# One magnitude sum of a ternary layer a unit earlier, and identity products in TensorE's last two pauses of a state-space mixer

## The chip, the cores and the metric

The kernel runs on all eight cores of one Trainium2 chip. Each core works by itself on its own copy of the data; nothing is exchanged between them. The metric is the device time in microseconds of the slowest core, so a stretch that is saved counts only where the core that ends last saves it.

A core has TensorE (PE; its weight loads are listed as PEld), VectorE (DVE), ScalarE (ACT), GpSimd (POOL) and the SyncE queue (SP) that issues most of the transfers. [...]

## The reference, cut to what matters

Four layers run one after the other, each with a residual and a layer norm. The change touches the end of the first and a preparation for the second.

```
x = layernorm(x + mixer(x))                # state-space mixer, 2 x 2048 tokens of 256 features
x = layernorm(x + ternary_ffn(x))          # three ternary weight matrices, 256 x 704
x = layernorm(x + linear_attention(x))     # causal linear attention with memories
x = layernorm(x + experts(x))              # 16 routed experts, one shared

# end of the mixer, for each chunk of 128 tokens
out = einsum('bld,ed->ble', yf * silu(z + z_bias), out_proj_w)

# the ternary layer
gamma = mean(abs(w))
q(w)  = clip(round(w / (gamma + EPS)), -1, 1)
```

## The kernel before, in words

A core takes one batch of 2048 tokens and one quarter of it as its own. The mixer goes over all 2048 tokens, in 16 chunks of 128 tokens. Its loop (`run`) goes through units `n`; four units (`s` = 0 to 3) make a chunk, so `UNITS` is 64, and the last chunk's units are n = 60 to 63. Each engine has a `body(i, m)` of its own that is written out in program order, and the engines meet only at semaphores: the order of the work is the order of the code.

The last chunk needs some more steps after unit 63. In a unit, the decayed scores of 16 heads are multiplied by x on TensorE (L368), copied by ScalarE and turned back by two transposes (L471) into `ps_diag`. VectorE adds half a chunk of that to `y` in four operations (`assemble`, L996). A whole chunk is then carried out over the next units:

- n % 4 = 0: TensorE waits for `assembled` and turns `y` by four transposes (L446) into `y_turn`; VectorE multiplies by the gate (L931, `yg`).
- ScalarE rounds `yg` (L645, `yg_hi`), GpSimd takes the rest (L820, `yg_lo`).
- n % 4 = 3: TensorE multiplies by the output weights, twelve products in three kinds (`product3`, L74 to L76) into `ps_misc`; VectorE adds the residual (`add_residual`, L976), and a unit or two later takes the row statistics (L949, L954).

For the last chunk these are n = 64, where `c == CHUNKS` for the first time, and n = 67. GpSimd's own large work in the mixer is the multiplication of `decay` by `cb` (L808).

The sums of the absolute values of the three ternary weight matrices are taken inside the mixer, from a half of `xbc` that is no longer used. They are loaded in the last quarter of the mixer (L253) and each is summed by one VectorE operation (L944, `SUMMED_AT`). After the loop TensorE adds them over the partitions (L582), and VectorE makes the limits for the next layer (L1002). A barrier of all engines ends the mixer. The ternary layer then begins with its loads, the layer-norm scales (L1027), eight transposes (L1089) and 20 identity products (`keep_busy`, L82), each of which stands as two MATMUL instructions in the trace.

Of the kernel before, what the change touches and what calls it, by code (L numbers as in the profile page):

```python
# [17 lines left out]
P = 128  # L18
CORES, BATCHES, QUARTERS = 8, 2, 4
TOKENS, D = 2048, 256  # L20
CHUNKS = TOKENS // P
# [8 lines left out]
UNITS = 4 * CHUNKS  # L30
# [14 lines left out]
def inside(i, per, k, end):  # L45

    return 0 <= per * i + k < end
# [23 lines left out]
def product3(nc, out, l_hi, l_lo, r_hi, r_lo, first, last):  # L71


    nc.tensor.matmul(out, l_hi, r_hi, start=first, stop=False)  # L74
    nc.tensor.matmul(out, l_hi, r_lo, start=False, stop=False)  # L75
    return nc.tensor.matmul(out, l_lo, r_hi, start=False, stop=last)  # L76


def keep_busy(nc, out, ident, count):

    for _ in range(count):
        nc.tensor.matmul(out, ident[:], ident[:], start=True, stop=True)  # L82
# [37 lines left out]
def mixer_phase(nc, ins, keep, scratch, u, ternary):  # L120
# [9 lines left out]
    with ExitStack() as ctx:  # L130
# [24 lines left out]
        ps_decay = b.ps("ps_decay", [P, 2, 512])  # L155
# [29 lines left out]
        ident, sum_masks, mov, stat = (keep[n] for n in ("ident", "sum_masks", "mov", "stat"))  # L185
# [25 lines left out]
        idle_half = xbc[:, :, 0:GROUP]  # L211
        PIECES = WEIGHT // GROUP
        magnitudes_of = [idle_half[:, k * PIECES:(k + 1) * PIECES] for k in range(3)]
        SUMMED_AT = (UNITS - 9, UNITS - 8, UNITS - 1)
        FIRST, AHEAD = -16, 18

        def tiles_at(n):
# [114 lines left out]
        def _(pe):  # L332
            def body(i, m):
                q, s = m // 4, m % 4
                n = 16 * i + m
                c = 4 * i + q
# [103 lines left out]
                        mm.then_inc(bt_done, 1)  # L440
                if inside(i, 4, q - 1, CHUNKS):
                    if s == 0:
                        pe.wait_ge(assembled, 8 * c)
                        pe.wait_ge(off_read, min(c + 1, CHUNKS))
                        for k in range(4):
                            mm = nc.tensor.transpose(y_turn[:, k * P:(k + 1) * P],  # L446
                                                     y[:, (q - 1) % 2].rearrange("t h p -> t (h p)")[:, k * P:(k + 1) * P], ident[:])
                        mm.then_inc(yt_done, 1)
                if inside(i, 4, q - 1, CHUNKS) and s == 3:
                    pe.wait_ge(yg_lo_ready, c)  # L450
                    if c == 1:
                        pe.wait_ge(wo_lo_ready, 1)

                    if inside(i, 4, q, CHUNKS):
                        pe.wait_ge(stage_read, n + 1)
                    if inside(i, 4, q + 1, CHUNKS):
                        pe.wait_ge(cb_ready, 2 * c + 4)
                    for k in range(4):
                        mm = product3(nc, ps_misc[:, 0:D], yg_hi[:, k, :], yg_lo[:, k, :],
                                      wo_hi[:, k, :], wo_lo[:, k, :], k == 0, k == 3)  # L460
                    mm.then_inc(out_done, 1)
# [114 lines left out]
            logs(0)  # L576
            pe.wait_ge(x_lo_ready, 1)
            run(pe, body)

            pe.wait_ge(gate_read, 4 * TILES)  # L580
# [255 lines left out]
        def _(v):  # L836
# [22 lines left out]
            def body(i, m):  # L859
# [73 lines left out]
                if inside(i, 4, q + 1, CHUNKS):  # L933
                    if s == 0:
# [4 lines left out]
                                                ALU.mult).then_inc(du_ready, 1)  # L939
                if n in SUMMED_AT:  # L940

                    k = SUMMED_AT.index(n)
                    v.wait_ge(ternary_in[k], 16)
# [1459 lines left out]
def build_program(nc, ins, out):  # L2403

    with ExitStack() as ctx:
        b = Buffers(nc, ctx, "all")
        u = b.sb("u", [P, CHUNKS, ROW])
        stored = nc.alloc_semaphore("out_stored")
        scratch = {"parts": nc.dram_tensor("parts_scratch", [H, CHUNKS, 3, P], BF16).ap()}
        ternary = {"limit": b.sb("limit", [P, 3]), "neg_limit": b.sb("neg_limit", [P, 3])}  # L2410
        with ExitStack() as mixer_ctx:
            keep = mixer_keep(nc, mixer_ctx)
            mixer_phase(nc, ins, keep, scratch, u, ternary)
        u_own = b.sb("u_own", [P, OWN, ROW])
        qkvo = {"wqkv_hi": b.sb("wqkv_hi", [P, KD, 3 * D], F32R), "wqkv_lo": b.sb("wqkv_lo", [P, KD, 3 * D], F32R),
                "w_hi": b.sb("wo_hi", [P, KD, D], F32R), "w_lo": b.sb("wo_lo", [P, KD, D], F32R), "ident": b.sb("ident", [P, P])}
        ffn_phase(nc, ins, u, ternary, qkvo)
        experts = expert_weights(nc, ctx)
        attention_phase(nc, ins, u, u_own, experts, qkvo)
        experts_phase(nc, ins, u_own, experts, qkvo["ident"], out, stored)  # L2420
# [18 lines left out]
```

## Time and profile before

| | us |
|---|---|
| median of 3 runs (730.88 to 748.21) | 731.45 |
| the profiled execution, its own time | 731.65 |
| its span, slowest core (core 4) | 729.9 |
| spans of the cores | 716.5 to 729.9 |
| mean granted TensorE clock, core 4 | 0.923 |

The span goes from a core's first to its last instruction. The time of the same execution is 1.75 us above the span of its slowest core. Since the cores don't wait for one another, the profile of each is read by itself; rows are of core 4 where nothing else is said. In the timeline a row merges equal instructions: its start, the time from the first one's start to the last one's end, and in brackets how long the engine was idle before it and what ended that.

### The profile page before, as it was taken

The page shows a single profiled execution, that of the slowest core. Times are in us where ns is not written, and L with a number is a line of the kernel's source. Part 1 is how long each engine was busy: PE and PEld are TensorE (multiplying, and loading weights), DVE is VectorE, ACT ScalarE, POOL GpSimd, SP SyncE. Part 2 cuts the span into 40 slices and gives each one's busy share as a digit, 9 for nine tenths or more (in the row PEclk, how much of TensorE's full clock was granted, in tenths as well). Part 3 has the DMA queues.
Part 4 walks back from the last instruction along what each step waited for, and adds up shares of the span by engine and source line. Part 5 has one row for each costly group of instructions (what it writes and reads, how often), then busy time and mean ns, then how long its engine had stood idle before and what let it go on. Part 6 is the DMA issues. An engine that isn't in the chain of part 4 may idle for free. (4 is left out here: it accounts for less than half of the span.)

```text
span 729.9 us, 15166 instructions; the slowest of 8 cores (716.5 to 729.9 us)
## 1 busy us (share of the span) xinstructions
PE 629.4 (86%) x5752; PEld 505.2 (69%) x5752; DVE 487.9 (67%) x1042; ACT 379.6 (52%) x659; POOL 333.7 (46%) x301
## 2 busy tenths in 40 slices
PE   5889999999999999989894599987997978689994
PEld 4767676666677766767663478876896766668883
DVE  2885878489754888443633688865998668655556
ACT  3693777878776778764431254423784501251320
POOL 3764857657554775665763300001643416222231
PEclk9996999999999999976867799997998989999998
DMA  8200100000000000040000500005241000000000
GB/s 250 94 20 5 36 13 13 14 10 10 13 14 14 13 15 14 6 143 13 15 18 1 192 0 1 1 1 165 87 131 32 2 2 0 3 2 0 1 1 29
DMA packets 32184, 25.47 MB, mean 35 GB/s; under 512 B 16248, under 2 KB 27828, under 8 KB 32112
## 3 DMA queue, kind: packets, MB, share of 16 engines
q1 hardware_dynamic: 30496, 22.90, 10.7%
q10 hardware_dynamic: 1616, 1.61, 0.7%
q8 instruction: 46, 0.75, 0.4%
q14 instruction: 26, 0.21, 0.1%
HBM read 23.18 MB, written 1.31 MB: 34 GB/s over the span
## 5 line engine op out<-in xcount | busy, mean ns | idle before, releaser
L808 POOL TENSOR_TENSOR mix_decay<-mix_decay,mix_cb 128x512 f32<-128x512 f32 x128 | 160.7, 1280 | 36.4 <-ACT mix_cb L667 21.6
L896 DVE SCALAR_TENSOR_TENSOR mix_xbc<-mix_ps_proj,keep_small,mix_xbc 128x512 f32<-128x512 f32 x144 | 107.7, 750 | 12.2 <-ACT mix_xbc L688 8.7
L619 ACT ACTIVATE mix_decay<-mix_ps_decay 128x1024 f32<-128x1024 f32 x64 | 65.8, 1028 | 45.7 <-PE mix_ps_decay L507 45.6
L74 PE MATMUL mix_ps_proj<-keep_x_hi,keep_w_hi 128*128 128x512 f32 x120 | 56.5, 471 | 7.7 <-DVE mix_xbc L896 4.3
L983 DVE TENSOR_TENSOR mix_state<-mix_state,mix_sums 128x256 f32<-128x256 f32 x32 | 28.5, 891 | 48.7 <-PE mix_ps_off L528 48.7
L368 PE MATMUL mix_ps_misc<-mix_decay,mix_x_blocks 128*32 128x128 f32 x1024 | 43.7, 291 | 14.3 <-POOL mix_decay L808 9.3
L688 ACT ACTIVATE mix_xbc<-mix_ps_proj,keep_small 128x512 f32<-128x512 f32 x48 | 37.4, 778 | 33.0 <-PE mix_ps_proj L76 33.0
L76 PE MATMUL mix_ps_proj<-keep_x_hi,keep_w_lo 128*128 128x512 f32 x120 | 49.4, 412 | 0.0
L2168 POOL TENSOR_TENSOR moe_h_lo<-moe_h,moe_h_hi 128x512 fp32r<-128x512 f32 (+1 forms) x20 | 22.3, 1124 | 59.2 <-ACT moe_h_hi L2144 59.2
L996 DVE TENSOR_TENSOR mix_y<-mix_y,mix_ps_diag 64x128 f32<-64x128 f32 x128 | 36.4, 284 | 19.3 <-PE mix_ps_diag L471 16.3
L75 PE MATMUL mix_ps_proj<-keep_x_lo,keep_w_hi 128*128 128x512 f32 x120 | 49.2, 410 | 0.0
L528 PE MATMUL mix_ps_off<-mix_state,mix_xbc 64*64 64x64 f32 x512 | 47.6, 240 | 0.0
L368 PEld LDWEIGHTS mix_ps_misc<-mix_decay,mix_x_blocks 128*32 128x32 f32 x1024 | 25.7, 113 | 31.2 <-issue 18.2
L528 PEld LDWEIGHTS mix_ps_off<-mix_state,mix_xbc 64*64 64x64 f32 x512 | 39.3, 150 | 7.7 <-issue 7.5
L507 PE MATMUL mix_ps_decay<-keep_mov,keep_stat 94*128 94x512 bf16 x128 | 41.6, 409 | 2.7 <-ACT mix_decay L619 2.7
L1421 POOL COPY sum_v_ones<-sum_before_own 128x16 f32<-128x16 f32 x12 | 5.1, 435 | 81.0 <-DMA sum_before_own<-before_own 78.8
L828 POOL TENSOR_TENSOR mix_d_over_dt<-mix_d_over_dt,keep_d_row 128x64 f32<-128x64 f32 x16 | 5.2, 323 | 72.9 <-DVE mix_d_over_dt L962 72.9
L74 PEld LDWEIGHTS mix_ps_proj<-keep_x_hi,keep_w_hi 128*128 128x128 f32 x120 | 23.7, 197 | 19.3 <-DVE mix_xbc L896 6.8
L641 ACT ACTIVATE mix_turned_y<-mix_ps_misc 128x256 f32<-128x256 f32 x64 | 24.4, 381 | 22.5 <-PE mix_ps_misc L368 21.5
L2134 ACT ACTIVATE moe_sil<-moe_ps_g 128x512 f32<-128x512 f32 x17 | 10.2, 599 | 49.5 <-PE moe_ps_g L76 49.5
L1413 POOL TENSOR_TENSOR experts_gu_lo<-sum_gu_raw,experts_gu_hi 128x512 fp32r<-128x512 f32 x17 | 24.2, 1424 | 24.8 <-ACT experts_d_hi L1383 24.8
L1155 ACT ACTIVATE ffn_sig<-ffn_ps_gate 128x512 f32<-128x512 f32 x24 | 14.4, 598 | 39.4 <-PE ffn_ps_up L1107 39.4
(447 smaller groups left out, 1884.7 us busy)
## 6 DMA issues: line engine op xcount, KB each, us to landing
sum_gu_raw<-w_gate_up SPq DMA_DIRECT2D x8, 512.0 KB, 3.7
keep_mov<-parts_scratch SPq DMA_DIRECT2D x192, 4.0 KB
all_u<-x_groups SPq DMA_DIRECT2D x4, 512.0 KB, 10.5
mix_xbc<-w_proj SPq DMA_DIRECT2D x4, 512.0 KB, 11.2
mix_x_res<-x SPq DMA_DIRECT2D x16, 128.0 KB, 2.1
sum_d_raw<-w_down SPq DMA_DIRECT2D x8, 256.0 KB, 4.0
keep_stat<-parts_scratch SPq DMA_DIRECT2D x96, 8.0 KB
mix_xbc<-w1T SPq DMA_DIRECT2D x1, 768.0 KB, 5.4
```

The costliest lines, as they stand in the source:

```text
L74: nc.tensor.matmul(out, l_hi, r_hi, start=first, stop=False)
L75: nc.tensor.matmul(out, l_hi, r_lo, start=False, stop=False)
L76: return nc.tensor.matmul(out, l_lo, r_hi, start=False, stop=last)
L368: mm = nc.tensor.matmul(stage[32 * k:32 * k + 32, t * P:(t + 1) * P], x_blocks[:, q % 2, h:h + 2].rearrange("z h b p -> z (h b p)"), decay ...
L507: mm = nc.tensor.matmul(ps_decay[:, t, :], stat[:, k, g, :], mov[:, k, g * 512:(g + 1) * 512], start=True, stop=True)
L528: mm = nc.tensor.matmul(out[:, cols], xbc[rows, 8 + k, toks], state[rows, k], start=True, stop=True)
L619: nc.scalar.activation(decay[:, unit % 2], ps_decay[:], ACT.Exp).then_inc(exp_done, 1)
L688: nc.scalar.activation(xbc[:, j, at:at + GROUP], projected, ACT.Identity, bias=conv_b[:, j:j + 1], scale=conv_w[:, j, 0:1]).then_inc(begun, 1)
L808: mm = nc.gpsimd.tensor_tensor(d4[:, t], d4[:, t], cb[:, sc % 2, g:g + 1, :].broadcast_to([P, 8, Q]), ALU.mult)
L896: mm = nc.vector.scalar_tensor_tensor(to, ps_proj[:, tile % 2], conv_w[:, j, 3 - d:4 - d], to, ALU.mult, ALU.add)
L983: nc.vector.tensor_tensor(st, st, el.broadcast_to([P, 4, 8, HP]), ALU.mult).then_inc(state_ready, 1)
L996: nc.vector.tensor_tensor(to, to, pairs[Q * a:Q * a + Q, :, a, blk, :], ALU.add).then_inc(assembled, 1)
```

## The change

`SUMMED_AT` gives the third sum to unit 62 instead of 63. In VectorE's `body` the sum stands behind `assemble` and ahead of the row statistics of the same unit. In unit 62 `assemble` is the first half of chunk 15; the second half comes at n = 64, so that the sum stood between the residual of chunk 14 (n = 63) and it.

On TensorE `keep_busy` adds nine identity products ahead of the wait for `assembled` at n = 64 and twelve ahead of the wait for `yg_lo` at n = 67. They write into `ps_decay`, which nothing reads any more, and wait for nothing.

```diff
@@ mixer_phase @@
-        SUMMED_AT = (UNITS - 9, UNITS - 8, UNITS - 1)
+        SUMMED_AT = (UNITS - 9, UNITS - 8, UNITS - 2)
...
                 if inside(i, 4, q - 1, CHUNKS):
                     if s == 0:
+                        if c == CHUNKS:
+                            keep_busy(nc, ps_decay[:, 0, 0:P], ident, 9)
                         pe.wait_ge(assembled, 8 * c)
...
                 if inside(i, 4, q - 1, CHUNKS) and s == 3:
+                    if c == CHUNKS:
+                        keep_busy(nc, ps_decay[:, 0, 0:P], ident, 12)
                     pe.wait_ge(yg_lo_ready, c)
```

VectorE's queue at the end of the mixer, from the statistics of chunk 12 (`mix_bn`) to the gate product of chunk 15 (`mix_yg`), before:

```order
L949 BN_STATS mix_bn<-all_u 128x6
L996 TENSOR_TENSOR mix_y<-mix_y,mix_ps_diag 64x16x8 x4
L953 COPY mix_bn_copy<-mix_bn 128x1
L954 BN_AGGR all_u<-mix_bn 128x2
L976 TENSOR_TENSOR all_u<-mix_ps_misc,mix_x_res 128x256
L944 TENSOR_REDUCE mix_mags<-mix_xbc 128x1
L996 TENSOR_TENSOR mix_y<-mix_y,mix_ps_diag 64x16x8 x4
L931 TENSOR_TENSOR mix_yg<-mix_ps_off,mix_gate 128x512
```

The same piece of VectorE's queue with the change (lines are four further down there):

```order
L953 BN_STATS mix_bn<-all_u 128x6
L1000 TENSOR_TENSOR mix_y<-mix_y,mix_ps_diag 64x16x8 x4
L948 TENSOR_REDUCE mix_mags<-mix_xbc 128x1
L957 COPY mix_bn_copy<-mix_bn 128x1
L958 BN_AGGR all_u<-mix_bn 128x2
L980 TENSOR_TENSOR all_u<-mix_ps_misc,mix_x_res 128x256
L1000 TENSOR_TENSOR mix_y<-mix_y,mix_ps_diag 64x16x8 x4
L935 TENSOR_TENSOR mix_yg<-mix_ps_off,mix_gate 128x512
```

The sum has moved from behind the residual of chunk 14 to ahead of it, and the second `assemble` follows the residual directly.

TensorE's queue from the last output product of chunk 14 to the first ones of chunk 15, before:

```order
L76 MATMUL mix_ps_misc<-keep_wo_hi,mix_yg_lo 128x256
L471 MATMUL mix_ps_diag<-keep_ident,mix_turned_y 128x128 x2
L446 MATMUL mix_ps_off<-keep_ident,mix_y 128x128 x4
L74 MATMUL mix_ps_misc<-keep_wo_hi,mix_yg_hi 128x256
L75 MATMUL mix_ps_misc<-keep_wo_lo,mix_yg_hi 128x256
```

With the change:

```order
L76 MATMUL mix_ps_misc<-keep_wo_hi,mix_yg_lo 128x256
L475 MATMUL mix_ps_diag<-keep_ident,mix_turned_y 128x128 x2
L82 MATMUL mix_ps_decay<-keep_ident 128x128 x9
L448 MATMUL mix_ps_off<-keep_ident,mix_y 128x128 x4
L82 MATMUL mix_ps_decay<-keep_ident 128x128 x12
L74 MATMUL mix_ps_misc<-keep_wo_hi,mix_yg_hi 128x256
L75 MATMUL mix_ps_misc<-keep_wo_lo,mix_yg_hi 128x256
```

The identity products stand on either side of the transposes of `y`; nothing else on TensorE has moved.

## Rows read from the trace of the kernel before

**Rows 1.** Spans and mean granted clocks of four cores

```profile
core 0: 716.5 us, clock 0.945
...
core 2: 729.1 us, clock 0.928
...
core 4: 729.9 us, clock 0.923
...
core 6: 727.9 us, clock 0.929
```

**Rows 2.** Timeline of core 4, from the last transposes into ps_diag to the last residual

```profile
389.07 0.38 PE L471 MATMUL mix_ps_diag<-keep_ident,mix_turned_y 128*128 128x128 f32 x2
389.27 0.42 DVE L976 TENSOR_TENSOR all_u<-mix_ps_misc,mix_x_res 128x256 f32<-128x256 f32 x1 [4.68 <-PE mix_ps_misc L76]
389.61 1.74 DVE L944 TENSOR_REDUCE mix_mags<-mix_xbc 128x1 f32<-128x1536 f32 x1
391.27 1.23 DVE L996 TENSOR_TENSOR mix_y<-mix_y,mix_ps_diag 64x128 f32<-64x128 f32 x4
...
392.55 1.11 PE L446 MATMUL mix_ps_off<-keep_ident,mix_y 128*128 128x128 f32 x4 [3.10 <-DVE mix_y L996]
393.76 0.69 DVE L931 TENSOR_TENSOR mix_yg<-mix_ps_off,mix_gate 128x512 f32<-128x512 f32 x1 [1.26 <-issue]
...
396.51 0.58 PE L74 MATMUL mix_ps_misc<-keep_wo_hi,mix_yg_hi 128*128 128x256 f32 x1 [2.84 <-POOL mix_yg_lo L820]
...
399.48 0.42 DVE L976 TENSOR_TENSOR all_u<-mix_ps_misc,mix_x_res 128x256 f32<-128x256 f32 x1 [4.42 <-PE mix_ps_misc L76]
```

**Rows 3.** Core 4, the same operations of the chunk before (PE, DVE, PE)

```profile
380.64 0.66 PE L446 MATMUL mix_ps_off<-keep_ident,mix_y 128*128 128x128 f32 x4 [0.90 <-DVE mix_y L996]
...
381.39 0.69 DVE L931 TENSOR_TENSOR mix_yg<-mix_ps_off,mix_gate 128x512 f32<-128x512 f32 x1 [0.81 <-issue]
...
387.56 0.38 PE L74 MATMUL mix_ps_misc<-keep_wo_hi,mix_yg_hi 128*128 128x256 f32 x1 [0.59 <-POOL mix_yg_lo L820]
```

**Rows 4.** Core 4: stretch, length, busy PE PEld DVE ACT POOL (instructions), PEclk, DMA

```profile
387.50:389.40 1.90, 1.84 (x14) 1.66 (x14) 0.13 (x1) 0.00 (x0) 0.00 (x0) 1.00 0.00 0
389.50:391.90 2.40, 0.00 (x0) 0.00 (x0) 2.34 (x5) 0.00 (x0) 0.00 (x0) 1.00 0.01 3
392.50:393.80 1.30, 1.11 (x4) 0.71 (x4) 0.04 (x1) 0.00 (x0) 0.00 (x0) 0.50 0.00 0
406.10:409.00 2.90, 2.87 (x14) 2.90 (x15) 0.00 (x0) 0.89 (x1) 0.00 (x0) 0.50 1.00 372
409.00:413.00 4.00, 4.00 (x36) 3.85 (x35) 2.38 (x2) 0.76 (x2) 0.15 (x1) 1.00 1.08 367
```

**Rows 5.** Core 4, five identity products at half clock; then forty: min/median/max ns

```profile
407.86 1.28 PE L82 MATMUL ffn_ps_out<-all_ident 128*128 128x128 f32 x5
...
L82 PE MATMUL ffn_ps_out<-all_ident x40: 274/275/422, 407.9 to 412.8; 128*128 128x128 f32 x40
```

**Rows 6.** Core 2, the last transposes into ps_diag and those of y

```profile
387.98 0.63 PE L471 MATMUL mix_ps_diag<-keep_ident,mix_turned_y 128*128 128x128 f32 x2
...
391.50 0.66 PE L446 MATMUL mix_ps_off<-keep_ident,mix_y 128*128 128x128 f32 x4 [2.89 <-DVE mix_y L996]
```

**Rows 7.** Core 6, stretches with columns as in rows 4

```profile
385.20:388.50 3.30, 3.30 (x14) 2.92 (x14) 0.36 (x2) 0.00 (x0) 0.00 (x0) 0.50 0.00 0
388.50:391.40 2.90, 0.03 (x1) 0.00 (x0) 2.77 (x6) 0.00 (x0) 0.00 (x0) 0.50 0.01 3
```

**Rows 8.** Core 4, an earlier magnitude sum and GpSimd's multiplications beside it

```profile
361.79 1.74 DVE L944 TENSOR_REDUCE mix_mags<-mix_xbc 128x1 f32<-128x1536 f32 x1
...
362.13 2.50 POOL L808 TENSOR_TENSOR mix_decay<-mix_decay,mix_cb 128x512 f32<-128x512 f32 x2
```

**Rows 9.** Cores 0 and 2, the limits are made (DVE, at the mixer's end)

```profile
391.94 0.15 DVE L1002 TENSOR_SCALAR all_neg_limit<-mix_ps_proj 128x3 f32<-128x3 f32 x1
...
399.09 0.15 DVE L1002 TENSOR_SCALAR all_neg_limit<-mix_ps_proj 128x3 f32<-128x3 f32 x1
```

## The prediction

> **What bounds the kernel now.** I read the cores first, since the slowest one is the time and each runs alone. Core 4 ends last at 729.9 us, core 2 at 729.1, core 6 at 727.9; core 0 is done at 716.5 [rows 1]. So a gain has to reach cores 4, 2 and 6 together.
>
> The edit touches one place, so I went to the timeline of core 4 around it. After unit 63 nothing of the mixer is left to overlap: the last chunk goes through one engine after another. TensorE's transposes into `ps_diag` start at 389.07, the residual of chunk 14 at 389.27, the magnitude sum takes VectorE from 389.61 for 1.74 us, and the second `assemble` starts at 391.27. TensorE sits idle 3.10 us until that is done, turns `y` at 392.55, idles 2.84 us more, starts the output products at 396.51, and the last residual follows at 399.48 [rows 2]. Each step here is on the path that ends the mixer: a microsecond less is a microsecond earlier for the barrier and all behind it.
>
> Then the clock. It is 1.00 from 387.5 to 389.4 and during the idle time, and 0.50 from 392.5 on [rows 4]. The chunk before shows the same steps at the full clock: transposes of `y` to gate product 0.75 us (380.64 to 381.39) against 1.21 now (392.55 to 393.76), and output products to residual 1.71 us (387.56 to 389.27) against 2.97 (396.51 to 399.48) [rows 2, 3]. The tail runs its TensorE work at half speed after idling.
>
> **The moved sum.** In unit 62 it stands ahead of chunk 14's residual, where VectorE has been idle for 4.68 us [rows 2]. It needs 1.74, its matrix was loaded long before (the other two sums, of loads issued with it, are taken seven units earlier), and behind it are only two small statistics operations that nobody waits for until the mixer ends. So it costs nothing there; without that cover it would cost its 1.74. At its old place the second `assemble` can start when the sum starts now, 389.61 instead of 391.27: 1.66 us. What is late next is TensorE's transposes into `ps_diag`, started at 389.07 and over 0.38 us later, at 389.45 [rows 2], so the 1.66 isn't cut short. `assemble` to the transposes of `y` stays 392.55 - 391.27 = 1.28, which would put them at 389.61 + 1.28 = 390.89.
>
> Could the sum slow GpSimd, whose multiplications TensorE waits for in units 62 and 63? Beside an earlier sum (361.79 for 1.74) two of them begin at 362.13 and take 2.50 together, and the sum takes its usual 1.74 [rows 8]. No slowing in either, so I take 0; the other bound is that they queue up for the whole sum, 1.74. [...]
>
> **The nine identity products.** Each is two instructions. At the full clock 36 instructions, nearly all of them such, go through in 4.00 us of 409.0 to 413.0 [rows 4]: 0.111 each. At half speed five take 1.28, the single one 0.42, so they start (1.28 - 0.42) / 4 = 0.215 apart [rows 5]. Eighteen cost 18 x 0.111 = 2.00 us at full, 18 x 0.215 = 3.87 at half. On core 4 they begin behind the two transposes, at about 389.07 + 2 x 0.11 = 389.29, at the full clock, and end at 391.29. The transposes of `y` are queued behind them and could have gone at 390.89: they are 0.40 late, and still 1.26 before the present 392.55.
>
> **The twelve.** They begin behind four transposes, 391.29 + 4 x 0.11 = 391.73, and need 24 x 0.111 = 2.66: until 394.39. The gate product comes 0.75 after the transposes, at 392.04, if the clock holds, and the output products follow 396.51 - 393.76 = 2.75 later [rows 2, 3], at 394.79. So the twelve fit, with 0.40 to spare; at half speed they would need 5.16 and hold the products up.
>
> **Does the clock hold?** Before it fell on core 4 TensorE had done nothing from 389.5 to 391.9 [rows 4]. With the change TensorE is occupied without a gap over 0.4 us from 387.5 until the products. Stretches like that keep 1.00 in the trace: 409.0 to 413.0 is mostly identity products [rows 4]. I take it as full to the end: transposes 1.21 - 0.75 = 0.46, products 2.97 - 1.71 = 1.26.
>
> **Sum on core 4:** 1.66 (sum moved) - 0.40 (nine outlast the pause) + 0.46 + 1.26 (clock) = 2.98 us. The products start at 394.79, the residual 1.71 later at 396.50.
>
> **Core 2** comes in at half speed: its `ps_diag` transposes take 0.63 at 387.98 where core 4's take 0.38, and by 391.50 its transposes of `y` take 0.66, at full speed [rows 6]. So the clock rises in its pause. The identity products start at 387.98 + 2 x 0.215 = 388.41; all at full they end at 390.4, all at half at 392.3. On core 4 the clock rose at 409.0, behind 2.9 us of unbroken work [rows 4], and core 2's products are such work; I take two instructions at half, an end near 390.6, 0.9 ahead of 391.50. Its transposes gain nothing, the products 1.26: 2.2 in all. Its bounds are 391.50 - 390.4 + 1.26 = 2.4, all at full, and a loss as in the second rival. **Core 6** is at 0.50 from 385.2 to 388.5, TensorE busy throughout, and stays there when it stops [rows 7]. The identity products carry on that busy stretch; I take a third of the eighteen at half, then full: 6 x 0.215 + 12 x 0.111 = 2.6 us from about 388.3, an end at 390.9. Its transposes of `y` now start some 2.9 us after it stops [rows 7], about 391.4, so they are 0.5 earlier, at the full clock 0.46 shorter, and the products 1.26: also 2.2.
>
> New spans: core 4 729.9 - 3.0 = 726.9, core 2 729.1 - 2.2 = 726.9, core 6 725.7. The slowest falls by 3.0. The profiled execution's time is 731.65, 1.75 above its span, which gives 728.7; the median of the runs is 731.45, 0.2 lower, which gives **728.5 us**.
>
> **What follows the mixer** is not touched, but varies. From the limits to the end core 0 needs 716.5 - 391.9 = 324.6 us and core 2 729.1 - 399.1 = 330.0 [rows 1, 9], for the same work. A mixer that ends 2 to 3 us earlier gets another draw from that. Its new ends on cores 4, 2 and 6 are about 397; core 2's value is already the long end, so I expect at most 1.5 to come back and at most 1.5 to be won: 727.0 to 730.2 is the forecast's own range. The identity products can't carry the clock into the next layer, whose TensorE work starts at 406.1, 6.6 us after the last residual, at 0.50 [rows 2, 4]; I count nothing there.
>
> **Rivals.**
> - *The later stages take it back.* The layers behind run on another phase of clock and transfers, and one of eight cores draws a long tail. For it: 5.4 us between cores for equal work [rows 1, 9]. Against: it needs over 1.7 more than core 2's 330.0. About 731.4.
> - *The clock isn't held or regained, and the filler is in the way* (the slower side). On core 6, at half speed in both pauses, the first eighteen end at 388.3 + 3.87 = 392.2, 0.75 after the present 391.4; transposes 0.85, twenty-four more 5.16, so the products start at 398.2 instead of 395.4: 2.8 late. It decides once more than about half of the eighteen run at half speed and the following twenty-four too. For it: core 6's clock did not rise after 3.3 busy microseconds [rows 7]. Against: core 4's rose after 2.9 [rows 4]. If it holds on the slowest core: 731.45 + 2.8 = 734.2.
> - *Only the moved sum pays.* The clock falls before the last products all the same; 1.25 to 1.7 are left: 730.1.
> - *The sum gets in GpSimd's way* in unit 62: 2.98 - 1.74 = 1.2 gained, 730.2. Against: [rows 8].
> - *The tail falls well too*, below 727.0: about 726.4.
>
> **Chances:** forecast (727.0 to 730.2) 0.60; taken back 0.17; filler in the way 0.06; only the sum 0.08; GpSimd 0.03; below 727.0 0.06. The range 726.6 to 731.9 leaves out the slower side and the edges of two others, under 0.2. A measurement of this kernel tells about 2% (14.6 us) from no change; no case comes near that, and what is left is a mechanism that I don't see: faster 0.01, within 2% 0.98, slower 0.01.
>
> **What would show it.** In the profile of the changed kernel: the sum directly behind the first `assemble` of chunk 15, the same idle time less 1.74 ahead of chunk 14's residual, and the second `assemble` 0.35 behind that; identity products of 0.27 with the transposes of `y` about 0.1 behind the last of them; twelve output products at 0.28 instead of 0.41 on every slow core; residual to residual 7.2 us instead of 10.2 on core 4. Wrong would be products at 0.41, or a gap of nothing between the twelve and the products, which would mean that the filler sets their start; and a mixer that ends 2 to 3 us earlier with spans that don't, which would be the tail.

## The result, and the profile after

Both kernels were run in turn, 19 times each. The median of the changed kernel is 731.14 us (728.95 to 776.29), that of the kernel before 736.11 us (730.88 to 757.21). The ratio is 0.9958, with a 95% interval of 0.9938 to 0.9979, which is 3.1 us of 731 (1.5 to 4.5). Executions in which one die ran disturbed are in these two medians but left out of every ratio and mean span here, so that the 5.0 us between the medians are not the gain. The change is faster by 0.4%, well within the 2% bound.

The cores first. In the profiled execution (730.24 us) core 6 ends last, where it was core 4 [rows 1]; core 4 is now the first to end:

```profile
core 0: 721.4 us, clock 0.946
...
core 2: 724.3 us, clock 0.942
...
core 4: 713.9 us, clock 0.950
...
core 6: 728.5 us, clock 0.935
```

The timeline of core 6, from the moved sum to the limits, answers to [rows 2, 3]:

```profile
378.76 4.94 POOL L812 TENSOR_TENSOR mix_decay<-mix_decay,mix_cb 128x512 f32<-128x512 f32 x4
...
381.24 1.75 DVE L948 TENSOR_REDUCE mix_mags<-mix_xbc 128x1 f32<-128x1536 f32 x1
...
387.65 0.63 PE L475 MATMUL mix_ps_diag<-keep_ident,mix_turned_y 128*128 128x128 f32 x2
...
387.89 0.42 DVE L980 TENSOR_TENSOR all_u<-mix_ps_misc,mix_x_res 128x256 f32<-128x256 f32 x1 [4.74 <-PE mix_ps_misc L76]
388.07 2.38 PE L82 MATMUL mix_ps_decay<-keep_ident 128*128 128x128 f32 x18
388.32 1.24 DVE L1000 TENSOR_TENSOR mix_y<-mix_y,mix_ps_diag 64x128 f32<-64x128 f32 x4
...
390.29 0.60 PE L448 MATMUL mix_ps_off<-keep_ident,mix_y 128*128 128x128 f32 x4
...
390.72 2.84 PE L82 MATMUL mix_ps_decay<-keep_ident 128*128 128x128 f32 x24
...
393.73 0.39 PE L74 MATMUL mix_ps_misc<-keep_wo_hi,mix_yg_hi 128*128 128x256 f32 x1 [0.17 <-POOL mix_yg_lo L824]
...
395.45 0.42 DVE L980 TENSOR_TENSOR all_u<-mix_ps_misc,mix_x_res 128x256 f32<-128x256 f32 x1 [3.17 <-PE mix_ps_misc L76]
...
396.58 0.15 DVE L1006 TENSOR_SCALAR all_neg_limit<-mix_ps_proj 128x3 f32<-128x3 f32 x1
```

The sum (L948) runs in VectorE's idle time, beside GpSimd's multiplications, four of which take 4.94 us. The second `assemble` (L1000) starts 0.43 us behind the residual, where the sum used to stand. The eighteen instructions of the nine identity products start at 388.07 and the transposes of `y` (L448) follow them at 390.29, although `assemble` was over at 389.56. The twelve products of the second pause end at 393.56, before the output products begin at 393.73; these lead to the residual in 1.72 us instead of 2.97 [rows 2]. From the transposes into `ps_diag` to the residual it is 7.80 us; on core 4 before it was 10.41 [rows 2].

The clock of core 6, columns as in [rows 4]. PEclk is the granted clock as a share of the full one: 0.50 or 1.00 in the rows of [rows 4], and a mean such as 0.91 where it changes within the stretch:

```profile
385.00:388.00 3.00, 3.00 (x14) 3.00 (x15) 0.11 (x1) 0.00 (x0) 0.00 (x0) 0.51 0.00 0
388.10:390.20 2.10, 2.10 (x19) 2.10 (x19) 1.36 (x5) 0.00 (x0) 0.00 (x0) 0.91 0.02 4
390.30:393.60 3.30, 3.27 (x30) 3.08 (x28) 1.27 (x4) 0.63 (x1) 1.19 (x1) 1.00 0.00 0
393.70:395.30 1.60, 1.57 (x14) 1.57 (x14) 0.00 (x0) 0.00 (x0) 0.00 (x0) 1.00 0.00 0
```

It comes in at half (0.51), rises within the nine (0.91 over them) and stays at 1.00 to the last product. In the first profile it stood at 0.50 over the same pause [rows 7]. The clock at which a core comes in shows in the two transposes into `ps_diag`: 0.63 us at half, 0.38 at full.

Behind the mixer something else shows. Core 6's wait for the first ternary weights, and its three ternary loads (kind, size, time from issue to landing):

```profile
410.43 1.02 DVE L1199 TENSOR_SCALAR ffn_below<-ffn_w_raw,all_neg_limit 128x1536 f32<-128x1536 f32 x1 [8.48 <-DMA ffn_w_raw<-w1T]
```

```profile
ffn_w_raw<-w2T ACTq DMA_DIRECT2D x1, 768.0 KB, 6.5
ffn_w_raw<-w1T SPq DMA_DIRECT2D x1, 768.0 KB, 11.8
ffn_w_raw<-w3T ACTq DMA_DIRECT2D x1, 768.0 KB, 14.9
```

VectorE waits 8.48 us for w1T, which lands 11.8 us after its issue; w2T, not needed for another 4 us, lands after 6.5. Core 6 is the worst case: over the eight cores of this profile w1T lands 6.9 to 11.8 us after its issue, 8.4 in the mean, and on every core behind w2T. On the other cores of this execution the comparison with w1T starts 8.9 to 13.0 us behind the limits, on core 6 13.8; before it was 8.7 to 10.5.

To compare kernels with so much drawn behind the mixer, I use two numbers: the **stretch** from the last transposes into `ps_diag` to the limits (mean of the eight cores of a profile), and the ratio. Two more times are counted from the limits: **first h** is the start of VectorE's first multiplication of the ternary layer's products (`ffn_h`, L1225), and **limits to end** is the rest of the core's span. Identity products that only keep TensorE busy are called **filler**. Before, the stretch is 11.1 us on cores that turn `y` at the full clock and 11.6 on the others, mean 11.3; after, 8.7 to 9.3, mean 8.95.

### The profile page after: what moved, and what is told of

Read it like the earlier page. It is cut to its first block and busy times, and to the rows that moved or that the text cites. A ratio compares the mean times of both kernels' runs of the same rounds, so it can differ in the third digit from the quotient of the medians.

```text
span 728.5 us, 15250 instructions; the slowest of 8 cores (713.9 to 728.5 us)
## 1 busy us (share of the span) xinstructions
PE 627.9 (86%) x5794; PEld 504.5 (69%) x5794; DVE 486.5 (67%) x1042; ACT 379.9 (52%) x659; POOL 334.3 (46%) x301
## 5 line engine op out<-in xcount | busy, mean ns | idle before, releaser
L812 POOL TENSOR_TENSOR mix_decay<-mix_decay,mix_cb 128x512 f32<-128x512 f32 x128 | 160.5, 1279 | 32.4 <-ACT mix_cb L671 19.1
L900 DVE SCALAR_TENSOR_TENSOR mix_xbc<-mix_ps_proj,keep_small,mix_xbc 128x512 f32<-128x512 f32 x144 | 107.6, 750 | 11.9 <-ACT mix_xbc L692 8.4
L1000 DVE TENSOR_TENSOR mix_y<-mix_y,mix_ps_diag 64x128 f32<-64x128 f32 x128 | 36.4, 284 | 21.7 <-PE mix_ps_diag L475 18.7
L2172 POOL TENSOR_TENSOR moe_h_lo<-moe_h,moe_h_hi 128x512 fp32r<-128x512 f32 (+1 forms) x20 | 22.3, 1124 | 59.2 <-ACT moe_h_hi L2148 59.2
L532 PE MATMUL mix_ps_off<-mix_state,mix_xbc 64*64 64x64 f32 x512 | 45.0, 231 | 0.0
L532 PEld LDWEIGHTS mix_ps_off<-mix_state,mix_xbc 64*64 64x64 f32 x512 | 36.9, 142 | 7.3 <-issue 7.0
L645 ACT ACTIVATE mix_turned_y<-mix_ps_misc 128x256 f32<-128x256 f32 x64 | 24.4, 382 | 24.1 <-PE mix_ps_misc L368 23.1
## 6 DMA issues: line engine op xcount, KB each, us to landing
all_u<-x_groups SPq DMA_DIRECT2D x4, 512.0 KB, 10.5
mix_xbc<-w_proj SPq DMA_DIRECT2D x4, 512.0 KB, 11.4
```

Source lines behind the costliest of these rows:

```text
L532: mm = nc.tensor.matmul(out[:, cols], xbc[rows, 8 + k, toks], state[rows, k], start=True, stop=True)
L812: mm = nc.gpsimd.tensor_tensor(d4[:, t], d4[:, t], cb[:, sc % 2, g:g + 1, :].broadcast_to([P, 8, Q]), ALU.mult)
L900: mm = nc.vector.scalar_tensor_tensor(to, ps_proj[:, tile % 2], conv_w[:, j, 3 - d:4 - d], to, ALU.mult, ALU.add)
L1000: nc.vector.tensor_tensor(to, to, pairs[Q * a:Q * a + Q, :, a, blk, :], ALU.add).then_inc(assembled, 1)
```

## The experiments

**Before and after once more, and each part alone.** All four on one chip. The parts alone are:

```diff
 # the sum alone: no keep_busy lines, and
-        SUMMED_AT = (UNITS - 9, UNITS - 8, UNITS - 1)
+        SUMMED_AT = (UNITS - 9, UNITS - 8, UNITS - 2)
 # the filler alone: both keep_busy lines, and SUMMED_AT as before
```

> The kernel before, unchanged, run as a kernel of its own so that the spans and stages of all eight cores can be read in more than one execution. Theory A (the change saves what it saves at the mixer's end, and the rest of the program takes an equal time): last transposes into ps_diag to the limits takes 10.9 to 11.5 us on every core, as in the first profile; ratio to before 1.000. Theory B (what follows the mixer is drawn anew in each execution and decides the slowest core): limits to end spreads again by 5 us or more between cores, and not always on the same cores. Both can hold; if the spread is under 2 us, B falls.

Measured: ratio 0.9994 (0.9938 to 1.0050). Stretch 11.1 or 11.6 on every core, mean 11.4. Limits to end is 324.3 to 333.6, a spread of 9.3 us for equal work, and the last core is another one in most executions. Theory B holds, and so does A's statement of the stretch.

> The whole change once more, on the chip of the other three. Theory A: last transposes into ps_diag to the limits 8.9 us on every core, 2.1 to 3.0 less than before, and the time falls by the same, ratio 0.996. Theory B: the same stretch is shorter by the same, but the wait for the first ternary weights (w1T) differs by up to 4 us between cores and decides which core ends last, so that single executions differ by more than 3 us around the ratio.

Measured: ratio 0.9976 (0.9936 to 1.0016), stretch 8.8 to 9.5, mean 9.1. The last two cores are 3 (330.5 from a tail of 335.4, w1T 11.9 us behind the limits) and 0. The mechanism repeats on each core; the ratio overlaps the first and by itself would not tell a gain.

> Only the third sum is moved, no identity products. Theory A: the second assemble starts 1.66 us earlier against the last transposes into ps_diag, everything behind it too; the output products still run at half clock (0.41 each), or at full in part where the shorter pause lets the clock stand. Stretch to the limits 9.2 to 9.8 us, ratio 0.998 (-1.7 us). Rival (only the filler matters, since the sum's place is hidden): stretch unchanged at 10.9 or more, ratio 1.000.

Measured: ratio 0.9952 (0.9913 to 0.9990); stretch 9.55 on five cores and 10.00 on three, 1.56 less than before in each kind. Core 2's timeline, and its clock in the output products:

```profile
388.21 0.63 PE L471 MATMUL mix_ps_diag<-keep_ident,mix_turned_y 128*128 128x128 f32 x2
388.45 0.43 DVE L976 TENSOR_TENSOR all_u<-mix_ps_misc,mix_x_res 128x256 f32<-128x256 f32 x1 [4.72 <-PE mix_ps_misc L76]
388.88 1.24 DVE L996 TENSOR_TENSOR mix_y<-mix_y,mix_ps_diag 64x128 f32<-64x128 f32 x4
...
390.17 0.66 PE L446 MATMUL mix_ps_off<-keep_ident,mix_y 128*128 128x128 f32 x4 [1.33 <-DVE mix_y L996]
...
393.67 0.58 PE L74 MATMUL mix_ps_misc<-keep_wo_hi,mix_yg_hi 128*128 128x256 f32 x1 [2.84 <-POOL mix_yg_lo L820]
...
396.64 0.43 DVE L976 TENSOR_TENSOR all_u<-mix_ps_misc,mix_x_res 128x256 f32<-128x256 f32 x1 [4.41 <-PE mix_ps_misc L76]
```

```profile
394.00:397.00 3.00, 2.82 (x14) 2.73 (x13) 0.36 (x1) 0.00 (x0) 0.00 (x0) 0.50 0.00 0
```

The shorter pause (1.33) does nothing for the products: they need 2.97 us at 0.50. The move is worth 1.56, not 1.66: `assemble` starts 0.43 behind the residual, 0.09 later than the sum did. That is 0.04 behind the end of the transposes into `ps_diag`, which take 0.63 here and 0.38 on a core at the full clock; these are probably what it waits for.

> Only the identity products, the sum stays in unit 63. Theory A: the pause is 3.1 us here, so the nine (2.0 at full clock, up to 2.4 with a rise within) end ahead of the assemble and delay nothing; products at 0.28 instead of 0.41, stretch to the limits 0.46 + 1.26 = 1.7 us shorter than before at most, 1.3 where the transposes of y had the full clock already; ratio 0.998. Rival (the filler costs what the clock gives back): stretch as before within 0.5 us, ratio 1.000.

Measured: ratio 0.9977 (0.9938 to 1.0017); stretch 9.8 on all cores, 1.3 and 1.75 less than before. Core 2:

```profile
385.92 2.17 PE L82 MATMUL mix_ps_decay<-keep_ident 128*128 128x128 f32 x18
...
387.90 1.23 DVE L1000 TENSOR_TENSOR mix_y<-mix_y,mix_ps_diag 64x128 f32<-64x128 f32 x4
...
389.19 0.66 PE L448 MATMUL mix_ps_off<-keep_ident,mix_y 128*128 128x128 f32 x4 [1.09 <-DVE mix_y L1000]
...
392.69 0.38 PE L74 MATMUL mix_ps_misc<-keep_wo_hi,mix_yg_hi 128*128 128x256 f32 x1 [0.17 <-POOL mix_yg_lo L824]
```

The eighteen instructions are over at 388.09, `assemble` at 389.13, and the transposes go 0.06 later: nothing is delayed. The parts alone save 1.6 and 1.5; together they save 2.3, so by these sums 0.8 is what the nine cost once the sum is out of the pause.

**More and less filler.** In the line for the first and the second pause:

```diff
-keep_busy(nc, ps_decay[:, 0, 0:P], ident, 9)     # second pause: 12
+keep_busy(nc, ps_decay[:, 0, 0:P], ident, 18)    # b2_double: 18 and 24
+keep_busy(nc, ps_decay[:, 0, 0:P], ident, 5)     # b2_five_twelve: 5 and 12
                                                  # b3_nine_only: 9 and 0; b3_twelve_only: 0 and 12
```

> 18 and 24 identity products instead of 9 and 12, the rest as in the changed kernel. Theory A (the filler sits on the path once it outlasts the pause, at 0.11 us for an instruction): transposes of y 18 x 0.11 = 2.0 us later, output products another 24 x 0.11 - 0.4 = 2.3 later, stretch from the last transposes into ps_diag to the limits 9.05 + 4.3 = 13.3 us, 2 more than before. Rival (TensorE's filler runs beside the waits and costs nothing): 9.1 us again. Ratio to before by theory A 1.001 to 1.004, though the draw of the stages behind blurs it.

Measured: ratio 1.0035 (1.0005 to 1.0064), stretch 12.9 to 13.8, mean 13.4. Core 2:

```profile
387.77 4.19 PE L82 MATMUL mix_ps_decay<-keep_ident 128*128 128x128 f32 x36
387.99 1.24 DVE L1000 TENSOR_TENSOR mix_y<-mix_y,mix_ps_diag 64x128 f32<-64x128 f32 x4
...
391.80 0.60 PE L448 MATMUL mix_ps_off<-keep_ident,mix_y 128*128 128x128 f32 x4
...
392.24 5.52 PE L82 MATMUL mix_ps_decay<-keep_ident 128*128 128x128 f32 x48
...
397.52 0.37 PE L74 MATMUL mix_ps_misc<-keep_wo_hi,mix_yg_hi 128*128 128x256 f32 x1
```

`assemble` ends at 389.23 and the transposes wait for the filler until 391.80; the products wait for the second lot until 397.52. The filler is on the path: 42 instructions more lengthen the stretch by 4.4 us, 0.11 each, as theory A has it.

> Five identity products instead of nine in the first pause, twelve in the second. Theory A (nine outlast the first pause, five don't): five end by 0.45 + 10 x 0.11 to 0.16 = 1.6 to 2.0 us behind the last transposes into ps_diag, the assemble lets the transposes of y go at 1.85; stretch 8.3 to 8.5 us if the clock still holds, 0.6 less than with nine. Rival (five are too few for the clock): products at 0.41, stretch near 9.6 as with the moved sum alone.

Measured: ratio 0.9978 (0.9952 to 1.0004), stretch 8.2 to 8.6, mean 8.4. Core 2:

```profile
385.43 1.49 PE L82 MATMUL mix_ps_decay<-keep_ident 128*128 128x128 f32 x10
385.68 1.24 DVE L1000 TENSOR_TENSOR mix_y<-mix_y,mix_ps_diag 64x128 f32<-64x128 f32 x4
...
386.97 0.66 PE L448 MATMUL mix_ps_off<-keep_ident,mix_y 128*128 128x128 f32 x4
...
387.47 2.84 PE L82 MATMUL mix_ps_decay<-keep_ident 128*128 128x128 f32 x24
...
390.48 0.39 PE L74 MATMUL mix_ps_misc<-keep_wo_hi,mix_yg_hi 128*128 128x256 f32 x1 [0.17 <-POOL mix_yg_lo L824]
```

Five end at 386.92, at the same time as `assemble`, the transposes go at once, and the products still run at the full clock (390.48 to 392.20). Four identity products fewer save 0.6 to 0.8 us of stretch, most of what nine cost: on four cores the transposes of `y` go unhindered, on the other four, where the filler runs at half speed for longer (1.93 us for its ten instructions on core 0 against 1.49 on core 2), they are still 0.2 to 0.4 late. A gain in time isn't shown, since the ratio is that of nine (0.9976 in the repeat).

> The sum moved, nine identity products in the first pause, none in the second. The question is which pause needs filling for the output products to run at the full clock. [...] Rival (the first pause alone decides): products at 0.28, stretch 9.05.

Measured, in one profiled execution: stretch 8.9 to 9.3, products at 0.28 on six cores of eight. On cores 2 and 6 the clock fell between the products. Core 2, from the last transposes into `ps_diag`:

```profile
386.93 0.38 PE L475 MATMUL mix_ps_diag<-keep_ident,mix_turned_y 128*128 128x128 f32 x2
...
387.47 1.23 DVE L1000 TENSOR_TENSOR mix_y<-mix_y,mix_ps_diag 64x128 f32<-64x128 f32 x4
...
389.15 0.60 PE L448 MATMUL mix_ps_off<-keep_ident,mix_y 128*128 128x128 f32 x4
...
392.60 0.39 PE L74 MATMUL mix_ps_misc<-keep_wo_hi,mix_yg_hi 128*128 128x256 f32 x1 [2.84 <-POOL mix_yg_lo L824]
...
393.06 0.29 PE L74 MATMUL mix_ps_misc<-keep_wo_hi,mix_yg_hi 128*128 128x256 f32 x1
...
394.22 0.41 PE L74 MATMUL mix_ps_misc<-keep_wo_hi,mix_yg_hi 128*128 128x256 f32 x1
```

The clock of core 2 from its transposes into `ps_diag` to those of `y`, in the second pause, and in the products up to 393.1 and behind that:

```profile
386.90:389.10 2.20, 2.20 (x22) 2.20 (x21) 1.47 (x5) 0.00 (x0) 0.00 (x0) 1.00 0.01 4
389.80:392.50 2.70, 0.00 (x0) 0.00 (x0) 1.27 (x4) 0.63 (x1) 1.22 (x1) 1.00 0.00 0
392.60:393.10 0.50, 0.50 (x4) 0.50 (x5) 0.00 (x0) 0.00 (x0) 0.00 (x0) 1.00 0.00 0
393.20:395.00 1.80, 1.80 (x12) 1.80 (x10) 0.00 (x0) 0.00 (x0) 0.00 (x0) 0.50 0.00 0
```

Six cores go by the rival; on two the products slow down from the fourth or fifth on, and take 2.5 us in all against 1.7 on the six. The second pause is 2.84 us on all eight, so its length alone doesn't decide. The two on which the clock fell are the two that came in at the full clock (0.38 for the transposes into `ps_diag`, where the six take 0.63). Their `assemble` starts 0.54 behind those transposes.

> The sum moved, nothing in the first pause, twelve identity products in the second. Theory A: the first pause is only 1.4 us with the sum moved; cores that enter at full clock keep it and lose nothing: stretch 8.2 to 8.4 us and products at 0.28. Cores that enter at half have nothing to raise the clock until the twelve, which then start at half (0.215 apart) and end 24 x 0.215 = 5.2 us behind the transposes instead of 3.5 needed: up to 1.7 us late, stretch 9 to 10.

Measured, in one profiled execution: stretch 8.2 to 8.3 on five cores, 9.2 to 9.4 on three. Core 1 of the first kind, core 0 of the second:

```profile
384.65 0.66 PE L448 MATMUL mix_ps_off<-keep_ident,mix_y 128*128 128x128 f32 x4 [1.33 <-DVE mix_y L1000]
...
385.15 2.84 PE L82 MATMUL mix_ps_decay<-keep_ident 128*128 128x128 f32 x24
```

```profile
386.07 1.12 PE L448 MATMUL mix_ps_off<-keep_ident,mix_y 128*128 128x128 f32 x4 [1.33 <-DVE mix_y L1000]
...
386.98 3.78 PE L82 MATMUL mix_ps_decay<-keep_ident 128*128 128x128 f32 x24
```

Each lot alone gets the full clock for most cores. Seven of the eight cores come in at half speed here, cores 0 and 1 among them. On three of the seven the clock hasn't risen by the transposes of `y`: these take 1.12 us against 0.66, and the second lot takes 3.78 against 2.84 and then holds up the products. With five in the first pause no core shows this.

**The wait behind the limits.** The second and third ternary loads go from ScalarE's queue to SyncE's, behind the first:

```diff
+            sp.dma_start(w_raw[:, 1].rearrange("p (k c) -> p k c", k=KD), ins["w2T"].rearrange("(k p) c -> p k c", p=P))\
+                .then_inc(w_in[1], 16)
+            sp.dma_start(w_raw[:, 2].rearrange("p (f c) -> p f c", f=FT), ins["w3T"].rearrange("(f p) c -> p f c", p=P))\
+                .then_inc(w_in[2], 16)
-            act.dma_start(w_raw[:, 1].rearrange("p (k c) -> p k c", k=KD), ins["w2T"].rearrange("(k p) c -> p k c", p=P))\
-                .then_inc(w_in[1], 16)
-            act.dma_start(w_raw[:, 2].rearrange("p (f c) -> p f c", f=FT), ins["w3T"].rearrange("(f p) c -> p f c", p=P))\
-                .then_inc(w_in[2], 16)
 # b2_sp_order_10 and b3_best also (b3_best with five in the first pause):
-            keep_busy(nc, ps_out[:, 0, 0:P], ident, 20)
+            keep_busy(nc, ps_out[:, 0, 0:P], ident, 10)
```

> The changed kernel with the three ternary weight loads on SyncE's queue in the order of use, instead of the first on SyncE's and the second and third on ScalarE's queue at the same moment. Theory B (the wait for the first weights, 8.5 to 13.9 us behind the limits, sets the start of the ternary layer and differs by core because several loads share the memory): the first weights land near 6 us behind the limits on every core, first h earlier by 1 to 3 us, spread between cores smaller; ratio to before 0.992 to 0.995. Rival (that start is set by the twenty identity products and VectorE's chain, not by the load): first h unchanged at 21 to 23 us.

Measured: ratio 0.9935 (0.9906 to 0.9963). w1T is used 6.3 to 8.4 us behind the limits (mean 7.4, 10.4 in the first profile after), first h at 18.4 to 20.8 (mean 19.4 against 23.1). The run with five and twelve, on the same chip, has 9.6 and 22.3, and its mean span is 722.4 us (11 executions) against 719.5 here (10). So theory B holds for the start of the ternary layer. That the loads share the memory, which it takes for the reason, isn't shown: w1T lands 5.3 us after its issue with the others behind it in its queue and 8.4 with them on another, and what they share can't be read from that. But although w1T now differs by only 2.0 us between cores, limits to end still goes from 323.0 to 332.5, as wide as in the kernel before. The edit also takes two issues off ScalarE's queue and puts the four loads for the next layer (wqT to woT) behind all three; what these do by themselves wasn't run.

> As the run before, and ten identity products instead of twenty at the start of the ternary layer, because with earlier weights the twenty (5.2 us, over 12.4 us behind the limits) could be what is late next. Theory B: first ternary product at 10 to 11 us behind the limits instead of 12.5, first h up to 2 us earlier than with twenty. Rival: the clock falls back to half for the first ternary products and takes back as much, first h equal or later.

Measured: ratio 0.9904 (0.9871 to 0.9937); first h at 17.9 to 20.2, mean 19.1, hardly earlier than with twenty. The two intervals overlap, so that ten are better than twenty isn't shown. Core 4's loads and its comparison with w1T:

```profile
ffn_w_raw<-w1T SPq DMA_DIRECT2D x1, 768.0 KB, 4.4
ffn_w_raw<-w2T SPq DMA_DIRECT2D x1, 768.0 KB, 5.9
ffn_w_raw<-w3T SPq DMA_DIRECT2D x1, 768.0 KB, 10.3
```

```profile
398.52 1.02 DVE L1199 TENSOR_SCALAR ffn_below<-ffn_w_raw,all_neg_limit 128x1536 f32<-128x1536 f32 x1 [1.12 <-DMA ffn_w_raw<-w1T]
```

> Five and twelve identity products at the mixer's end, the three ternary loads in the order of use on one queue, ten identity products at the start of the ternary layer. If the parts add up: stretch 8.4 us, first weights 6.5 to 8.5 us behind the limits, first h 19 us behind them, ratio 0.9895 to before, 0.001 below the same with nine. Rival (the filler's 0.7 us is drawn away behind the mixer): ratio 0.9904 again.

Measured: 727.19 us median, ratio 0.9910 (0.9880 to 0.9939), stretch 8.3, w1T at 7.6, first h at 19.3. It is faster than the kernel before and doesn't differ from the same with nine. Its interval ends where that of the change begins (0.9939 and 0.9938), and the two were not timed on one chip, so that it is faster than the changed kernel isn't shown. That 0.7 us of stretch brings time on top isn't shown.

## Why the prediction was right or wrong, point by point

- **The moved sum:** forecast 1.66. `assemble` started 2.20 us behind the transposes into `ps_diag` on core 4 before; on cores that come in at the full clock it now starts 0.54 behind them (`b3_nine_only`), which is the 1.66. On cores that come in at half it is 2.24 to 0.67, and the stretch gains 1.56: the transposes named as "late next" take longer there. In the profile after all eight cores came in at half. The sum is hidden in unit 62 as said, and GpSimd isn't slowed: the four multiplications around it take 4.94 us, or 1.24 each, where two beside the earlier sum took 2.50 [rows 8] and all 128 of the mixer take 1.28 in the mean. So the rival in which the sum gets in GpSimd's way falls; its 1.74, for multiplications that queue up behind the sum, was an estimate that no run shows.
- **The nine:** late by 0.40 forecast. On cores at the full clock that is what the runs show: the transposes of `y` start 2.22 us behind those into `ps_diag` with nine (`b3_nine_only`, cores 2 and 6) and 1.82 with nothing in the pause (`b3_twelve_only`, core 7). In the profile after they start 2.44 to 3.03 behind, where 1.96 would be unhindered at half speed: 0.5 to 1.1 late, 0.7 in the mean (0.8 by the sum 1.56 + 1.5 - 2.3). There the filler starts at half speed: 2.38 us for eighteen on core 6 against 2.17. My estimates for cores 2 and 6 allowed for that (filler ends 2.6 and 3.0 behind the transposes into `ps_diag`; core 6 now shows 2.64, core 2 2.61), that for core 4 didn't, since it came in at the full clock.
- **The twelve:** fit with 0.17 us to spare on core 6, 0.40 forecast.
- **The clock:** 0.46 and 1.26 forecast; products to residual 1.72 on core 6 as forecast, and full on all eight cores in both profiles. From the nine to the last product no core of the profile after has a pause of TensorE over 0.17 us, and the clock, once at 1.00, stays there on all eight until these are through. That busy stretches keep it rested on one stretch of [rows 4]; the eight cores of the profile before bear it out: the clock falls 105 times, and in the 3.4 us before a fall TensorE was busy for at most 78% of the time. But a long pause isn't needed for a fall. At 391.9 core 4 had been idle for 2.5 us; at 361.2 it fell from 1.00 to 0.50 with TensorE busy for 1.96 of 3.40 us and no pause over 1.14:

```profile
357.80:361.20 3.40, 1.96 (x26) 1.55 (x30) 3.19 (x9) 2.13 (x4) 3.03 (x4) 1.00 0.05 9
361.30:364.70 3.40, 3.40 (x38) 2.06 (x27) 2.56 (x3) 1.79 (x3) 3.40 (x4) 0.50 0.01 1
```

  The slower rival (half speed throughout) did not come; doubling the filler shows that filler can indeed hold the path up.
- **Sum at the mixer's end:** forecast 3.0 on core 4 and 2.2 on 2 and 6; measured 2.6, 2.2 and 2.6, and 2.4 in the mean of all eight (11.33 to 8.95), 2.3 with the repeats. Core 4 falls short because it came in at half this time: its `assemble` starts 0.13 later than it would at full, and the nine hold its transposes up 0.72 instead of 0.40.
- **The step that failed** is the last: "the median of the runs is 731.45, 0.2 lower, which gives 728.5", and ahead of it the new spans of cores 4, 2 and 6. I took the median of three runs as the level of the kernel and the slow cores of one execution as the slow cores. Core 4 was forecast to end at 726.9, level with the last, and ended first at 713.9. As for the level, the executions of the kernel before that the three later sets of ratios rest on have medians of 733.8, 732.9 and 733.5 us, so that the base was 1.5 to 2.3 too low. None of the changed kernel's 19 runs was as fast as 728.5 (the lowest is 728.95), and its 731.14 is 2.6 above the forecast and outside its own range, 727.0 to 730.2, though inside the wider one.
- **Luck:** the forecast's relative change (728.5 / 731.45 = 0.9960) is close to the ratio (0.9958). That is luck in part: the forecast rests on 3.0 us saved on core 4, the mean core saved 2.4 at the mixer's end and 1.7 of its span, and the interval of the ratio goes from 1.5 to 4.5 us. The time itself lies beside the rival in which the later stages take it back (731.4), but the ratio, whose interval leaves out 1, shows that they didn't take back all.
- **What follows the mixer:** "core 2's value is already the long end", 330.0, and at most 1.5 more. Wrong: core 2 has 335.3 in the profile after. I had the rival of a long tail but priced it from two cores of one execution. One part of it that I didn't name is the landing of w1T: the two cores that use it last (13.0 and 13.8 us behind the limits) have the two longest tails, 335.3 and 331.9. Loads in order go with a mean span of 719.5, where five and twelve on the same chip have 722.4, about as much as the whole change; but the tails differ as much as before, so the landing of w1T isn't the whole of it.

**What is open.** The mean span of all cores moved less than the stretch: from 724.5 (26, 28 and 11 executions of the kernel before: 724.6, 724.5, 724.4) to 722.8 with the change (stretch -2.3, span -1.7), 723.3 with the sum alone (-1.7, -1.2), 723.8 with the filler alone (-1.5, -0.7), 722.4 with five (-3.0, -2.1), and up to 727.8 with double (+2.0, +3.3). Each mean has a standard error of 0.3 to 0.8 us. It looks as if 0.5 to 1.3 us were drawn back behind the mixer, more with filler than without; none of these differences is more than about twice its error, so this isn't shown. In the profiles the first h is 23.1 and 22.5 us behind the limits with the change and 21.8 and 22.0 before, so some of it may lie ahead of the first h. By what, no run here settles. Nor is it known why cores differ once the ternary layer runs: behind the first h the rest of the span differs by 6.4 us between cores in the repeat of before and by 8.2 with the loads in order. In the repeat of before, first h is at 24.1 on core 4 and the rest still takes 3 us more than on the median core.

## What to carry to other kernels

Filler that keeps a clock up belongs in a pause up to its length and not beyond: past that each instruction was on the path here, with 0.11 us of stretch, and an edit that shortens the pause must shorten the filler with it (nine ended 1.04 us ahead of `assemble` with the sum in the pause, and held the transposes of `y` up 0.7 without it). Count its length at the clock that the core comes in with (eighteen instructions took 2.17 us on one core and 2.38 on another); core 4 came in at full in the profile before and at half in its repeat. A gain of 0.4% of the slowest of eight independent cores should be forecast as a ratio; for the level a median of three runs and one profile's ranking of the cores are a draw, not a base. Before spending effort on a stretch's end, look at what the first wait of the next stage is for, and whether a later transfer lands ahead of it (here w2T 5.3 us after its issue, w1T 8.4).

## What the runs showed that I had not expected

- Three 768 KB loads issued within 0.5 us on two queues land so that the one needed first is second: 8.4 us after issue in the mean of the eight cores against 5.3 for w2T, and 11.8 against 6.5 on core 6. In one queue, in order, w1T lands after 5.3 us in the mean (4.3 to 6.3; with ten products 5.5, and 4.4, 5.9 and 10.3 for the three on core 4). What delays w1T beside the two others isn't shown, nor why w2T, issued 0.4 us earlier, lands 2.4 to 5.7 us before it on the eight cores.
- VectorE and GpSimd can both take longer beside each other in the ternary quantization, 2.71 us against 1.82 and 2.23 against 1.28. Core 6 of the profile after, start and duration first:

```profile
412.56 6.69 POOL L1175 TENSOR_TENSOR all_wqkv_lo<-ffn_qkvo_raw,all_wqkv_hi 128x512 fp32r<-128x512 f32 x3 [18.88 <-ACT all_wqkv_hi L1168]
...
415.40 2.71 DVE L1201 SCALAR_TENSOR_TENSOR ffn_w_q<-ffn_w_raw,all_limit,ffn_below 128x1536 fp32r<-128x1536 f32 x1
```

  The first product with the mask (L1201), which begins before GpSimd does, takes 1.82 us, the next, beside GpSimd's subtractions, 2.71; and the three subtractions take 6.69, or 2.23 each, where one alone takes 1.28 (core 4 with the loads in order and ten products). There, where GpSimd starts behind the first two products and 0.3 us into the third, L1201 takes 1.82 all three times; on core 6 of the same execution the third takes 2.73. So loads in order can save VectorE 0.9 us there too, where its third product begins ahead of GpSimd. By what the two slow each other isn't shown.
- With no filler in the second pause, 2.84 us of idle TensorE left six cores of eight at the full clock (products at 0.28). The two whose clock fell in the middle of the products had come in at the full clock; on the six it had risen within the nine.
